# Queries and keys of thirteen heads from seven half-depth products of summed tokens and weights, with values and output tiles spread over head pairs

### What does this kernel compute?

```python
x = x + attn(layernorm(x), W_K, W_Q, W_V, W_O)
k = einsum('ihd,bpd->biph', W_K, x)      # i: 16 heads, d: 512, h: 128
q = einsum('ihd,bpd->biph', W_Q, x)
v = einsum('ihd,bpd->biph', W_V, x)
scores = einsum('biph,biqh->biqp', k, q)
attn = softmax(causal(scores) / sqrt(128))
z = einsum('biqp,biph->biqh', attn, v)
out = einsum('df,bqf->bqd', W_O, z_flat)
x = x + xattn(layernorm(x), context, ...)
x = x + moe(layernorm(x), ...)
```

### What was edited?

For heads 1 to 13 the 2 x 2 block product (query and key weights by the two halves of the width; tokens by width half and token half) is made from 7 products, each over 2 chunks (42 matmuls), some of them of sums of weights (`ws`, made anew for each head by VectorE, ScalarE and GpSimd) and of sums of tokens (`tx`, made once near the start). One result is kept by ScalarE; VectorE adds the others up. Two of a pair's four value results and four of its seven output tiles move to the other head of the pair, ahead of the transposes; z of h comes before the scores of h+1 where h is below 14. The zero tile `zt` gets another place.

```diff
+SEVEN = range(1, 14)
+ORDER = (1, 2, 6, 7, 5, 4, 3)
...
+            def product_pe(h, i):
+                u, p = ("p", h, i), wqk[h % 2]
+                q, k = toks(0, 128), toks(128, 128)
+                low_k, high_k = (0, 1), (2, 3)
+                a = {1: (p, low_k, q), 2: (p, high_k, q), 3: (ws, high_k, q), 4: (p, high_k, k), 5: (ws, high_k, k),
+                     6: (ws, low_k, q), 7: (ws, low_k, k)}[i]
...
+                pj_wait(u)
+                for c in range(2):
+                    t = mm3(PJ[u][:, 0:HT], at(a[0], ALL, a[1][c], a[2]), at(b[0], ALL, b[1][c], b[2]), c == 0, c == 1)
+                t.then_inc(*pj_full.did(u))
...
             for h in range(NH - 1):
-                for n, j in QK:
-                    qk_pe(h + 1, n, j)
+                if h + 1 in SEVEN:
+                    for i in ORDER:
+                        product_pe(h + 1, i)
+                else:
+                    for n, j in QK:
+                        qk_pe(h + 1, n, j)
+                if h % 2:
+                    v_pe((h + 1) // 2, (4, 6))
+                elif 0 < h < 14:
+                    o_pe(h // 2 - 1, range(3, NA))
                 turn_p(h)
+                if h < 14:
+                    z_pe(h)
                 scores_pe(h + 1)
-                z_pe(h)
-                if h % 2:
-                    v_pe(h // 2 + 1)
-                    o_pe(h // 2, range(NA))
+                if h == 14:
+                    z_pe(h)
+                elif h % 2:
+                    o_pe(h // 2, range(3 if h < 13 else NA))
+                else:
+                    v_pe(h // 2 + 1, (0, 2))
...
+            def ws_sum(h):
+                q, k = toks(0, 128), toks(128, 128)
+                q0, q1, k0, k1 = (wqk_f[h % 2][:, z, c] for c in (q, k) for z in (slice(0, 2), slice(2, 4)))
+                w.wait_ge(*wqk_lo[h])
+                e.tensor_tensor(k1, k0, k1, ALU.add).then_inc(*own.step())
...
+            def sums(h):
...
+                w.wait_ge(*pj_act["p", h, 1])
+                full(2)
+                add(q[:, 0, n0], 2, part[0][:, :]).then_inc(*pj_dve.did(("p", h, 2)))
+                full(6)
+                add(part[1][:, :], 6, part[0][:, :]).then_inc(*pj_dve.did(("p", h, 6)))
+                full(7)
+                add(part[2][:, :], 7, part[1][:, :]).then_inc(*pj_dve.did(("p", h, 7)))
+                full(5)
+                add(q[:, 1, n1], 5, part[2][:, :]).then_inc(*last_key.did(h))
+                add(part[1][:, :], 5, part[1][:, :]).then_inc(*pj_dve.did(("p", h, 5)))
+                full(4)
+                add(q[:, 1, n0], 4, part[2][:, :]).then_inc(*pj_dve.did(("p", h, 4)))
+                full(3)
+                add(q[:, 0, n1], 3, part[1][:, :]).then_inc(*pj_dve.did(("p", h, 3)))
...
# VectorE, near the start: 8 operations on 128 x 896, then the rests of the four tx
+            qk_dve(0, (0,))
+            tx_whole(b11, 0, 0)
...
+            e.tensor_tensor(t4, b21, t2, ALU.subtract).then_inc(*tx_set.did(0))
+            qk_dve(0, (1,))
+            ws_sum(1)
+            v_dve(0, (0,))
+            tx_low(1)
+            tx_low(0)
+            v_dve(0, (4,))
+            tx_low(2)
+            tx_low(3)
             shift(0)
             normalise(0)
# VectorE, each head
             for h in range(NH - 1):
-                qk_dve(h + 1)
+                if h + 1 in SEVEN:
+                    sums(h + 1)
+                else:
+                    qk_dve(h + 1)
+                if h % 2:
+                    v_dve((h + 1) // 2, (4,))
+                elif 0 < h < 14:
+                    o_add(h // 2 - 1, range(3, NA))
                 pt_copy(h)
+                if h + 2 in SEVEN:
+                    ws_sum(h + 2)
+                if h < 14:
+                    z_low(h)
                 shift(h + 1)
-                z_low(h)
...
# ScalarE, each head with h + 1 in SEVEN
+                    keep_act(h + 1)
+                    wqk_hi_act(h + 2)
...
+                    pt_copy(h)
+                    z_act(h)
+                    if h + 2 in SEVEN:
+                        ws_hi_act(h + 2)
+                    exp_act(h + 1)
```

More of the change, by code:

```diff
@@ L124, in decoder_layer @@
         epsc = sb("epsc", [128, 2], F32)
+        zt = over("zt", [128, RW], F32, place[0])
         xn = [sb("xn0", [128, D], F32)]
@@ L165, in decoder_layer @@
         end_a = place[0]
+        ws = [over(f"ws{n}", [128, KC, 256], F32R, end_a + i * KC * 1024) for i, n in enumerate(("hi", "lo"))]
+        o = end_a + 2 * KC * 1024
+        tx, tx_f, part = [], [], []
+        for i in range(4):
+            tx_f.append([over(f"tx_f{i}{n}", [128, 2, HT], F32, o + k * 8 * HT) for k, n in enumerate("ab")])
+            tx.append([over(f"tx{i}{n}", [128, 2, HT], F32R, o + k * 8 * HT) for k, n in enumerate(("hi", "lo"))])
+            o += 16 * HT
+        for i in range(3):
+            part.append(over(f"part{i}", [128, HT], F32, o))
+            o += 4 * HT
         ctx = [pair(f"ctx{i}", [128, KC, MS]) for i in range(2)]
@@ L171, in decoder_layer @@
         wkv = pair("wkv", [128, KC, 2, D])
-        zt = over("zt", [128, RW], F32, wide)
         room = {
@@ L277, in decoder_layer, with qk_uses, within, behind @@
         VB = (0, 2, 4, 6)
-        pj_uses = [("qk", 0, n, j) for n, j in QK] + [("v", 0, b) for b in VB]
+        def qk_uses(h):
+            return [("p", h, i) for i in ORDER] if h in SEVEN else [("qk", h, n, j) for n, j in QK]
+        def within(h):
+            if h % 2:
+                return [("v", (h + 1) // 2, b) for b in (4, 6)]
+            return [("o", h // 2 - 1, j) for j in range(3, NA)] if 0 < h < 14 else []
+        def behind(h):
+            if h % 2:
+                return [("o", h // 2, j) for j in range(3 if h < 13 else NA)]
+            return [("v", h // 2 + 1, b) for b in (0, 2)] if h < 14 else []
+        def by_act(u):
+            return (u[0] == "p" and u[2] == 1) or (u[0] == "qk" and u[3] == 1) or (u[0] == "v" and u[2] % 4 == 2)
+        pj_uses = qk_uses(0) + [("v", 0, b) for b in VB]
         for h in range(NH - 1):
-            pj_uses += [("qk", h + 1, n, j) for n, j in QK] + [("z", h, g) for g in range(2)]
-            if h % 2:
-                pj_uses += [("v", h // 2 + 1, b) for b in VB] + [("o", h // 2, j) for j in range(NA)]
+            pj_uses += qk_uses(h + 1) + within(h) + [("z", h, g) for g in range(2)] + behind(h)
         pj_turn = len(pj_uses)
         pj_uses += [("z", NH - 1, g) for g in range(2)] + [("o", NH // 2 - 1, j) for j in range(NA)]
-        def by_act(u):
-            return (u[0] == "qk" and u[3] == 1) or (u[0] == "v" and u[2] % 4 == 2)
         PJ, pj_before, pj_last = {}, {}, {4: ("s", 0), 5: ("s", 1)}
@@ L292, in decoder_layer @@
                 kb_last = pj_last[0], pj_last[1]
-            i = n % 4 + (2 if n >= pj_turn else 0) if n + 1 < len(pj_uses) else 6
+            i = (n % 4 if n < pj_turn else (n - pj_turn) % 4 + 2) if n + 1 < len(pj_uses) else 6
             PJ[u], pj_before[u], pj_last[i] = banks[i], pj_last.get(i), u
@@ L443, in decoder_layer @@
         pj_act = sig("pj_act", [u for u in pj_uses if by_act(u)])
+        last_key = sig("last_key", SEVEN)
+        ws_set, ws_hi, ws_lo = (sig(n, SEVEN) for n in ("ws_set", "ws_hi", "ws_lo"))
+        tx_set, tx_hi, tx_lo = sig("tx_set", [0]), sig("tx_hi", (1, 0, 2, 3)), sig("tx_lo", (1, 0, 2, 3))
         scored, masked, shifted = sig("scored", GH), sig("masked", GH), sig("shifted", GH)
@@ L547, in qk_pe, with v_pe @@
                 i.then_inc(*pj_full.did(u))
-            def v_pe(p):
+            def product_pe(h, i):
[5 more added lines that the diff above has]
+                w.wait_ge(*wqk_lo[h])
+                if i in (1, 2, 3):
+                    b = xT, low_k if i == 1 else high_k, toks(HT if i == 3 else 0, HT)
+                else:
+                    j = {5: 0, 6: 1, 7: 2, 4: 3}[i]
+                    w.wait_ge(*tx_lo[j])
+                    b = tx[j], low_k, toks(0, HT)
+                if i not in (1, 2):
+                    w.wait_ge(*ws_lo[h])
+                pj_wait(u)
+                for c in range(2):
+                    t = mm3(PJ[u][:, 0:HT], at(a[0], ALL, a[1][c], a[2]), at(b[0], ALL, b[1][c], b[2]), c == 0, c == 1)
+                t.then_inc(*pj_full.did(u))
+            def v_pe(p, groups=VB):
                 w.wait_ge(*wv_lo[p])
                 w.wait_ge(*xT_done[1][NA - 1])
-                for b in VB:
+                for b in groups:
                     u = ("v", p, b)
@@ L562, in scores_pe @@
                 q = qk[h % 2]
-                for n in range(2):
-                    w.wait_ge(*pj_dve["qk", h, n, 0])
-                    w.wait_ge(*pj_act["qk", h, n, 1])
+                if h in SEVEN:
+                    w.wait_ge(*pj_dve["p", h, 2])
+                    w.wait_ge(*last_key[h])
+                    w.wait_ge(*pj_dve["p", h, 4])
+                    w.wait_ge(*pj_dve["p", h, 3])
+                else:
```

(181 more changed lines are left out.)

### Where does the old version spend its time?

One profiled execution on the slowest core, in us unless ns is written; L12 is line 12 of the kernel. 1 busy time (PEld: TensorE's weight loads), 2 busy tenths in 40 slices (PEclk: granted clock), 3 DMA queues, 4 the chain that ended last, 5 costly groups with the idle time before them and its releaser, 6 DMA issues.

```text
span 951.1 us, 17920 instructions
## 1 busy us (share of the span) xinstructions
PE 928.6 (98%) x7270; PEld 806.8 (85%) x7270; DVE 541.2 (57%) x1178; ACT 456.3 (48%) x1109; POOL 176.2 (19%) x136
## 2 busy tenths in 40 slices
PE   7999999999999999999999999999999999999996
PEld 6999999999999999877777777777778887999995
DVE  6253535444444444484645546546466866888883
ACT  6251414242323233436667666566576244666651
POOL 2121212020202022411011011011000620222323
PEclk9999999999999999999999999999999999999998
DMA  6110632020201003212110010010022585999983
GB/s 215 45 67 14 215 106 67 23 67 23 67 23 67 23 24 111 66 57 79 56 35 24 12 34 23 13 34 12 2 101 96 191 269 199 331 297 283 302 220 44
DMA packets 31329, 93.60 MB, mean 98 GB/s; under 512 B 6176, under 2 KB 9488, under 8 KB 29328
## 3 DMA queue, kind: packets, MB, share of 16 engines
q1 hardware_dynamic: 26944, 83.27, 26.0%
q0 software_dynamic: 4304, 9.19, 4.8%
HBM read 73.80 MB, written 16.81 MB: 95 GB/s over the span
## 4 chain that ended last, share of the span: by engine, by line
PE 89%; DVE 6%; ACT 2%; issue 1%; DMA 1%; SPq 0%; POOL 0%; DVEq 0%
PE bank L524 24%; PE bank L525 23%; PE bank L526 23%; PE bank L733 3%; PE bank L750 3%; PE bank L571 3%; PE bank L596 3%; PE bank L700 1%; PE bank L583 1%; PE bank L847 1%; PE bank L760 1%; PE bank L855 1%; PE bank L612 1%; DVE kT L1601 1%; DMA xa<-x 1%
## 5 line engine op out<-in xcount | busy, mean ns | idle before, releaser
L1181 ACT ACTIVATE ee<-bank 125x448 f32<-125x448 f32 x192 | 91.0, 547 | 22.0 <-PE bank L733 21.0
L524 PE MATMUL bank<-xT_hi,wqk_hi 128*128 128x448 f32 x256 | 94.9, 371 | 0.7 <-DVE xT_lo L1426 0.7
L525 PE MATMUL bank<-xT_hi,wqk_lo 128*128 128x448 f32 x256 | 93.0, 363 | 0.0
L526 PE MATMUL bank<-xT_lo,wqk_hi 128*128 128x448 f32 x256 | 93.0, 363 | 0.0
L524 PE MATMUL bank<-wkv_hi,ctx_hi 128*125 128x512 f32 x192 | 80.3, 418 | 2.7 <-DVE kn L1592 2.0
L1426 DVE TENSOR_TENSOR E_lo<-F,E_hi 128x940 fp32r<-128x940 f32 (+3 forms) x62 | 80.7, 1324 | 3.5 <-ACT E_hi L997 2.8
L525 PE MATMUL bank<-wkv_hi,ctx_lo 128*125 128x512 f32 x192 | 76.1, 396 | 0.0
L526 PE MATMUL bank<-wkv_lo,ctx_hi 128*125 128x512 f32 x192 | 75.7, 394 | 0.0
L524 PE MATMUL bank<-wv_hi,xT_hi 128*112 128x256 f32 x256 | 72.2, 282 | 0.0
L525 PE MATMUL bank<-wv_hi,xT_lo 128*112 128x256 f32 x256 | 71.8, 280 | 0.0
L526 PE MATMUL bank<-wv_lo,xT_hi 128*112 128x256 f32 x256 | 71.6, 280 | 0.0
(11 more groups left out here) (334 smaller groups left out, 2395.2 us busy)
## 6 DMA issues: line engine op xcount, KB each, us to landing
F<-wexp SPq DMA_DIRECT2D x14, 1408.0 KB, 7.6
F<-wexp SPq DMA_DIRECT2D x14, 768.0 KB
wqk_f<-wqk SPq DMA_DIRECT2D x16, 512.0 KB, 3.4
ctx_f<-ctx SPq DMA_DIRECT2D x24, 250.0 KB, 2.7
slots<-zt SPq DMA_DIRECT2D x1, 5397.0 KB, 19.7
xg<-slots SPq DMA_DIRECT2D x21, 256.0 KB, 7.9
wv_f<-wv SPq DMA_DIRECT2D x8, 512.0 KB, 3.5
wo_f<-wo SPq DMA_DIRECT2D x8, 512.0 KB, 3.3
```

Source lines behind the costliest of these rows:

```text
L524: e.matmul(out, a[0], b[0], start=first, stop=False)
L525: e.matmul(out, a[1], b[0], start=False, stop=False)
L526: return e.matmul(out, a[0], b[1], start=False, stop=last)
L1181: e.activation(ee[(4 * n + r) % 8][:, :], SX[r][0:MS, 0:4 * T], ACT.Exp, scale=0.25).then_inc(*x_exped.did((n, r)))
```

### What were the times without the change?

| what | before |
|---|---|
| median of 3 runs | 952.19 us |
| profiled execution | 952.88 us, span 951.1 us |
| granted TensorE clock, mean | 0.997 |
| TensorE matmul busy | 928.6 us (98%) |
| VectorE busy | 541.2 us (57%) |
| ScalarE busy | 456.3 us (48%) |
| GpSimd busy | 176.2 us (19%) |
| TensorE on the chain that ended last | 89% |
| window 40 to 100 us: TensorE, VectorE, ScalarE, GpSimd busy | 59.80, 28.10, 20.63, 9.47 us |

### What did the forecast say?

TensorE was taken to bound self-attention. Matmuls removed (-16.1 us), z waits (+6), the start (+1.5) and shorter groups (+2) summed to -6.6 us: 945.5 us, with 8 chances in 10 for 939 to 951.

### What happened to the run time?

About level: a run takes 0.49% less time than it did.

The changed kernel takes 948.17 us (median of 6 runs, 947.31 to 949.91) against 953.34 us for the kernel before (6 runs, 951.93 to 953.77): a ratio of 0.9951, 95% interval 0.9938 to 0.9964, or 5.2 us less. 16.1 us of matmuls were forecast to go, and most of that came back as waiting. The profiled execution of the changed kernel took 948.18 us.

What follows compares the result with a forecast made beforehand.

Steps and rivals of the forecast that it cites:

- a step of 0.206: Query and key matmuls of a head: 0.206 us each, so the 78 taken out save 16.1 us, all on the path.
- z behind its transposes: z directly follows its head's transposes: waiting of 0.6 us at even heads, 0.3 at odd ones, about 6 us over 14 heads.
- the token sums fit: Near the start: eight sums, at most 2 x 0.62 us each, fit beside queries, keys and values of head 0.
- the forecast wait: Near the start: ScalarE's exponentials precede the kept product, so the fifth product waits for a bank, about 1.5 us.
- Shorter groups with more waits at their starts: Products of a head: seven short groups replace four, with more waits at their starts, about 2 us.
- the slow side: VectorE's longer queue delays transposes, z and bank releases 1.5 us per head: 21 us back, about 957 us; chance of slower 0.10.

### Why was the prediction right, and where its steps missed?

**The outcome.** The change makes the kernel 5.2 us faster (948.17 against 953.34 us). 945.5 us with a range of 939 to 951 was forecast: the direction and the range held, and the gain was 5.2 us where 6.6 had been forecast from a base of 952.2. That it came so near is partly luck. 9.5 us were forecast to come back (6 of waits of z, 1.5 near the start, 2 for shorter groups); the waits found are 12.6 us, with a loss of 4.0 that the sum had no term for in place of one of 2 that did not occur.

**The main cause.** TensorE is the limit of self-attention (busy for 59.8 of 60 us between 40 and 100 us before the change), and 78 of its matmuls are gone. With the new order alone and all matmuls left in, a pair of heads took 49.88 us; with the products, 47.47. That is 0.201 us for each of 12 matmuls, 15.7 us for the 78, where 16.1 had been forecast from a step of 0.206. Most of it is given back in waits that did not exist before: 6.1 us of z waiting for the copy of the turned probabilities, 4.0 us at the hand-over to the context products, and 2.5 us near the start. That leaves 15.7 - 12.6 = 3.1 us; the profiled executions differ by 4.7. Of the remaining 1.6 us, 0.9 lie behind self-attention, where nothing was changed. Some 0.5 lie in z itself: from the transposes to the next group a pair of heads needs 4.86 + 4.64 us where it needed 4.35 twice, so 0.80 us more and not the 0.88 of the waits listed. For the rest no row gives a reason. With the three waits attacked together (banks two places on, scores ahead of z at even heads, one GpSimd operation later) the kernel took 939.45 us, 13.5 us less than before.

**z behind its transposes: right.** Forecast were 0.6 us at even heads and 0.3 at odd ones, 6 us in all; measured were 14 waits of up to 0.55 and 0.33 us, 6.1 us. At an even head VectorE's copy did stand behind the addition of the last output tile, as forecast (addition at 146.63 for 0.69 us, copy at 147.23). The new order without any product shows the same 14 waits, 5.9 us, and takes 960.03 us against 953.11. So it is the order that costs, not the sums of the products on VectorE. With the scores back ahead of z at the seven even heads, 3.8 us of waits went and the kernel took 943.84 us.

**The hand-over: missed altogether.** The sum had no term for the end of self-attention. The four banks are dealt out in a ring by a running number, 175 results before and 214 after. The 39 additional ones (3 for each of 13 heads) turn the ring by 39 mod 4 = 3 places: z of head 14, whose rest VectorE takes behind the mask and ScalarE's exponentials, moves from banks 1 and 2 to banks 0 and 1. Bank 0 is where the first context product goes. TensorE idles 2.34 us, and behind it the granted clock falls to its lower level, 1.2 GHz. Windows of the changed kernel (stretch; its length; busy time and instructions of TensorE, its weight loads, VectorE, ScalarE, GpSimd; granted clock; DMA share and GB/s):

```profile
392.00:394.00 2.00, 0.93 (x2) 0.82 (x3) 1.57 (x4) 2.00 (x9) 0.00 (x0) 0.70 0.44 128
394.00:396.00 2.00, 2.00 (x6) 1.51 (x5) 0.29 (x1) 0.27 (x2) 0.00 (x0) 0.50 0.00 0
396.00:398.00 2.00, 2.00 (x9) 1.57 (x9) 0.00 (x0) 0.35 (x2) 0.00 (x0) 0.94 0.00 0
```

The next matmuls start 0.43 us apart instead of 0.23. Idle time and low clock make the stretch between the transposes of heads 14 and 15 longer by 4.0 us (14.0 against 10.0). With the ring two places later and nothing else changed, the stretch is 10.0 us again, and the kernel took 946.31 us. The page "TensorE: Matmul & The Clock Gate" of the Trainium skill, section on the HAM clock gate, says that TensorE's clock is gated down after idleness and opened again by sustained work; the trace agrees, with 0.50 granted from 394 to 396 us and 1.00 again from 398.

**The start: the token sums do not fit, and the loss was sized too small.** Forecast was that the token sums fit beside the work of head 0 and that 1.5 us are lost because ScalarE's exponentials stand ahead of the eviction of the kept product. That wait was 0.2 us, since another of 2.3 us came before it and hid it: VectorE is late with a query copy, whose bank the third group of values needs, because it stands behind eight token sums. I took these at no more than 1.24 us each, 9.9 us for all; they took from 22.27 to 34.71 us, 12.4 us, since the first two ran beside GpSimd and took 2.98 and 3.28 us instead of 1.08. With one of the two GpSimd operations moved away the second sum took 1.08 us, this wait vanished, and the forecast one appeared: 1.10 us for the kept product (946.81 us in all). So the forecast wait is real and of about the size forecast, and the step that failed is that the token sums fit. In the three profiles in which the clock fell behind the 2.3 us wait, 0.9 to 1.4 us came on top (52.5, 52.8 and 53.0 against 51.6 us to the first transposes).

**Shorter groups with more waits at their starts, 2 us: not there.** The 42 matmuls of seven products run from 156.99 to 165.49 us, 0.202 us each, no slower than the 0.206 of the 48.

**VectorE keeps up, so the slow side does not come: right, but not for the reason given.** The forecast compared busy times: some 5 us more per head of 24, and additions shorter than their products. With the same products and sums in the order of before, VectorE is no busier (64% of the time from 64 to 411 us in both), and yet that kernel took 983.94 us, 30.8 more than before. It had 27.3 us of waits for banks in which z lay behind the softmax, and behind most of the long ones the lower clock, which cost some 12 us, an estimate from the granted clock in windows of 2 us. Each long wait (3.67 us in one) contains about 2.2 us in which a small scaling on VectorE was held up by GpSimd's work for the weight sums. What saves the change is its new order, which does two things at once: between z and the banks' next users it puts value or output results, and VectorE and ScalarE evict z ahead of the softmax. No run tries one without the other. The new order alone costs 6.9 us, the products alone cost 30.8, both together save 5.2: neither is judged without the other.

### What carries over to other kernels?

Matmuls taken off a saturated TensorE are worth their step (0.20 us each here) only as long as every result still finds a free bank. So when results per iteration change, write down for each bank who uses it next, above all where a stage ends, since a ring dealt by a running number turns with the count. Put independent work between a transpose and what consumes its copy. Compare queues in order rather than busy shares.

### What did the runs show of the hardware?

- VectorE and GpSimd hold each other up. A VectorE sum of two SBUF tiles takes 1.08 us alone and 2.98 or 3.28 beside a GpSimd operation of 2.4 us, and the next GpSimd operation of that size took 3.24 itself. The ends fit one engine waiting for the other's operation to end: GpSimd's first ends at 24.30 us and the sum issued at 22.27 ends at 25.25; GpSimd's second ends at 27.50 and the next sum at 28.45. The page "SBUF — State Buffer" of the Trainium skill, section "Who interferes with whom", says that a VectorE instruction with two SBUF inputs contends with a GpSimd instruction that reads SBUF, since its second input comes through the shared read interface. The trace agrees.
- A tiny operation can be caught by it as well: four numbers per row scaled in place took 1.59 us beside GpSimd and 0.17 without it, in the changed kernel. VectorE:

```profile
151.75 0.62 DVE L1638 TENSOR_REDUCE nm<-sm 112x4 f32<-112x448 f32 x1
152.40 1.59 DVE L1640 TENSOR_SCALAR nm<-nm 112x4 f32<-112x4 f32 x1
...
155.21 0.17 DVE L1640 TENSOR_SCALAR nm<-nm 112x4 f32<-112x4 f32 x1
```

GpSimd worked from 151.55 for 2.42 us, so until 153.97; the scaling ends at 153.99. The reduction just before it (151.75) ran beside the same GpSimd operation and took 0.62 us, as it does without (0.62 at 154.55).
- A gap of 2.3 to 2.5 us on TensorE was followed by the lower clock in all four profiles that have it at the hand-over (0.50 granted in at least one window of 2 us behind it). Near the start the same gap was followed by it in three profiles (0.66, 0.69 and 0.66 granted from 35 to 40 us with the ring moved, with the scores first and with the seven products alone), and not in the profile of the changed kernel (1.00). A longer gap did not always bring it either: with the seven products alone five gaps of 3.65 to 4.24 us did and one of 3.65 did not. The same wait near the start can thus cost 2.3 us in one execution and 3.2 to 3.7 in another, which may be part of why the changed kernel's runs spread over 2.6 us.
